# Where the stage barrier of a state-space layer stands, and where its running sums read from

## What was changed

The barrier that ends stage 1 moves from behind the twelve running sums to the point where `dt` is ready. `DTU` is formed in three pieces behind it. ScalarE copies each block of `dt`, by rows and turned, into PSUM banks as well (`place`), and each running sum takes its added operand from PSUM and its other operand from SBUF as before. The running sums go block by block and count up a semaphore, on which the weights and the first two decays wait. The first weights, turns and decays of stage 2 are woven between the three `place` calls.

```diff
+PLACES = ((0, 2), (4, 6), (0, 2))
 # GpSimd
-                pool.wait_ge(dt_ready, b + 1)
-                pool.wait_ge(u_ready, b * DB + DB)
-                nc.gpsimd.tensor_tensor(DTU.rearrange("p d t -> p (d t)"), DT.rearrange("p d t -> p (d t)"),
-                                        U.rearrange("p d t -> p (d t)"), ALU.mult)
                 stage_end(pool, b, 1)
+                def drive_input(d):
+                    nc.gpsimd.tensor_tensor(DTU[:, d, :], DT[:, d, :], U[:, d, :], ALU.mult).then_inc(dtu_ready, 1)
                 def numerator(u):
+                    if u % NS == 0:
+                        pool.wait_ge(dtu_ready, b * DB + (u // NS + 1))
...
+                drive_input(0)
                 numerator(0)
+                drive_input(1)
+                drive_input(2)
 # ScalarE
-                act.wait_ge(dt_ready, b + 1)
-                for i in range(DB):
-                    nc.scalar.activation(DTT[:, i, :].rearrange("p (w h) -> p w h", w=SIDE),
-                                         turned(DT[:, i, :]), ACT.Copy).then_inc(dt_turned, 1)
                 stage_end(act, b, 1)
+                def place(d):
+                    row, col = banks(PLACES[d][0]), banks(PLACES[d][1])
+                    if d == 2:
+                        act.wait_ge(s_ready, b * (4 * DB) + 2)
+                    nc.scalar.activation(row, DT[:, d, :], ACT.Copy).then_inc(dt_placed, 1)
+                    nc.scalar.activation(grid(DTT[:, d, :]), turned(DT[:, d, :]), ACT.Copy).then_inc(dt_placed, 1)
+                    act.wait_ge(dt_placed, b * (3 * DB) + (3 * d + 2))
+                    if d == 2:
+                        act.wait_ge(s_ready, b * (4 * DB) + 4)
+                    nc.scalar.activation(col, DTT[:, d, :], ACT.Copy).then_inc(dt_placed, 1)
                 def decays(u, c):
                     if u >= 1:
                         act.wait_ge(h_ready, b * (UNITS * 4) + (4 * u - 2 + 2 * c))
+                    else:
+                        act.wait_ge(s_ready, b * (4 * DB) + (10 + 2 * c))
...
                 def weights(u):
                     for k in (0, 2):
+                        if u % NS == 0:
+                            act.wait_ge(s_ready, b * (4 * DB) + (u // NS * 4 + k + 2))
...
+                place(0)
+                place(1)
                 weights(0)
+                turn(0)
+                place(2)
+                weights(1)
+                act.wait_ge(dt_placed, b * (3 * DB) + 3 * DB)
                 decays(0, 0)
-                turn(0)
                 for u in range(UNITS):
                     decays(u, 1)
-                    if u == 0:
-                        weights(1)
                     if u + 2 < UNITS:
                         weights(u + 2)
 # VectorE
-                dve.wait_ge(dt_ready, b + 1)
-                for k in range(4):
-                    for i in range(DB):
-                        if k == 2:
-                            dve.wait_ge(dt_turned, b * DB + (i + 1))
-                        src = (DT if k < 2 else DTT)[:, i, :]
-                        to = S[:, i, k, :]
+                stage_end(dve, b, 1)
+                for i in range(DB):
+                    for k in range(4):
+                        dve.wait_ge(dt_placed, b * (3 * DB) + (3 * i + (1 if k < 2 else 3)))
+                        src, a, to = (DT, DTT)[k // 2][:, i, :], banks(PLACES[i][k // 2]), S[:, i, k, :]
                         if k % 2:
-                            src, to = src[:, ::-1], to[:, ::-1]
-                        v.tensor_tensor_scan(to, src, src, 0.0, ALU.add, ALU.max)
-                stage_end(dve, b, 1)
+                            src, a, to = src[:, ::-1], a[:, ::-1], to[:, ::-1]
+                        v.tensor_tensor_scan(to, a, src, 0.0, ALU.add, ALU.max).then_inc(s_ready, 1)
```

More of the change, by code:

```diff
@@ L232, in build @@
         dt_ready = sem("dt_ready")
-        dt_turned = sem("dt_turned")
+        dt_placed = sem("dt_placed")
+        dtu_ready = sem("dtu_ready")
         s_ready = sem("s_ready")
```

## The program it belongs to

```python
dt = jax.nn.softplus(dt @ W_dt + b_dt)
A = -jnp.exp(A_log)
log_dA = jnp.einsum('bld,dn->bldn', dt, A)
dB_u = jnp.einsum('bld,bln->bldn', dt, B_mat) * u[..., None]
log_decay = jnp.cumsum(log_dA, axis=1)
decay = jnp.exp(log_decay)
h = decay * jnp.cumsum(dB_u / (decay + 1e-12), axis=1)
y = jnp.einsum('bldn,bln->bld', h, C_mat)
```

## Baseline

| what | us |
| --- | --- |
| median of three runs | 4691.87 (4689.80 to 4692.66) |
| the profiled execution's own time | 4694.65 |
| its span | 4692.9 |
| GpSimd busy, share of the span | 2828.5, 60% |
| VectorE busy, share of the span | 3306.7, 70% |
| ScalarE busy, share of the span | 2902.6, 62% |
| `dt` ready, first image (start of the running sums) | 95.53 |
| the last running sum of the first image ends (115.10 + 13.17) | 128.27 |
| first ScalarE instruction of stage 2, first image | 128.40 |
| first numerator on GpSimd, first image, after an idle time of 28.33 that a DMA ended | 132.63 |
| first scan over decay and drive, first image | 137.44 |

### Its profile

How to read it: one execution, slowest core, us unless ns; L and a number is a source line. 1 busy time by engine, 2 the same in 40 slices (tenths; PEclk the granted TensorE clock), 3 DMA queues, 4 the chain that set the end, 5 groups by cost and what they waited for, 6 DMA issues and landing times.

```text
span 4692.9 us, 30502 instructions
## 1 busy us (share of the span) xinstructions
PE 3639.4 (78%) x8528; PEld 1523.5 (32%) x8528; DVE 3306.7 (70%) x2096; ACT 2902.6 (62%) x2011; POOL 2828.5 (60%) x1392
## 2 busy tenths in 40 slices
PE   4688888889368888888937888788893788888888
PEld 1233333345123333334412333333441233333344
DVE  5888886176588888617658888861765888886176
ACT  3899974054399997405339999640533999963053
POOL 2899995120289999512029999951202999995120
PEclk7899999889689999988968999998996899998899
DMA  0222221000022222100002222200000222220000
GB/s 16 90 90 93 94 71 31 0 0 0 16 90 95 94 90 75 26 0 0 0 16 98 90 90 90 80 20 0 0 5 12 99 90 90 90 88 13 0 0 7
DMA packets 63254, 229.04 MB, mean 49 GB/s; under 512 B 8656, under 2 KB 9472, under 8 KB 61536
## 3 DMA queue, kind: packets, MB, share of 16 engines
q1 hardware_dynamic: 63072, 226.91, 14.5%
HBM read 223.21 MB, written 3.67 MB: 48 GB/s over the span
## 4 chain that ended last, share of the span: by engine, by line
PE 35%; POOL 35%; issue 14%; DVE 9%; DVEq 3%; ACT 2%; DMA 1%; POOLq 1%; SPq 0%
PE PS L941 35%; POOL ARENA L417 26%; POOL ARENA L403 9%; DVEq L306 3%; DVE PS L683 2%; DMA STREAM<-in_x 1%; PE PS L1157 1%; DVE ST L654 1%; DVE ARENA L912 1%; DVE ARENA L723 0%; DVE ARENA L869 0%; DVE ARENA L683 0%; DVE PS L681 0%; DVE ARENA L697 0%; DVE ARENA L698 0%
## 5 line engine op out<-in xcount | busy, mean ns | idle before, releaser
L941 PE MATMUL PS<-ARENA,IDENT 128*128 128x512 f32 x3872 | 1815.1, 610 | 690.6 <-DVE ARENA L748 404.5
L748 DVE TENSOR_TENSOR_SCAN ARENA<-PS,ARENA 128x1024 f32<-128x1024 f32 x768 | 1751.7, 2286 | 277.0 <-POOL ARENA L417 260.5
L417 POOL TENSOR_TENSOR ARENA<-ARENA 128x1024 f32<-128x1024 f32 x768 | 1797.2, 2411 | 0.3
L941 PE MATMUL PS<-ARENA 128*128 128x512 f32 (+8 forms) x3360 | 1381.0, 571 | 110.8 <-DVE ARENA L912 27.8
L941 PEld LDWEIGHTS PS<-ARENA,IDENT 128*128 128x128 f32 x3872 | 696.6, 190 | 1805.1 <-DVE ARENA L748 681.5
L941 PEld LDWEIGHTS PS<-ARENA 128*128 128x128 f32 (+5 forms) x3360 | 599.5, 184 | 882.5 <-issue 766.9
L550 ACT ACTIVATE ARENA<-ARENA,GCOL,A 128x2048 f32<-128x2048 f32 x384 | 783.2, 2088 | 2.4
L385 POOL TENSOR_TENSOR ARENA<-ARENA 96x1024 f32<-96x1024 f32 (+1 forms) x136 | 324.6, 2387 | 447.6 <-ACT ARENA L502 436.9
L541 ACT ACTIVATE ARENA<-ARENA 128x1024 f32<-128x1024 f32 x192 | 386.3, 2012 | 0.0
L550 ACT ACT_TABLE_LOAD x188 | 241.2, 1283 | 112.1 <-DVEq L306 108.8
L623 ACT ACTIVATE ARENA<-ARENA,A 128x4608 f32<-128x4608 f32 x48 | 197.8, 4136 | 176.6 <-PE PS L941 175.6
(11 more groups left out here) (123 smaller groups left out, 2473.0 us busy)
## 6 DMA issues: line engine op xcount, KB each, us to landing
ARENA<-bc_rows SPq DMA_DIRECT2D x288, 512.0 KB, 4.5
STREAM<-bc_rows SPq DMA_DIRECT2D x96, 512.0 KB, 3.5
STREAM<-in_x SPq DMA_DIRECT2D x8, 768.0 KB, 6.0
ARENA<-in_w SPq DMA_DIRECT2D x8, 576.0 KB, 8.8
ARENA<-in_ke SPq DMA_DIRECT2D x4, 1008.0 KB, 13.2
out_x<-STREAM SPq DMA_DIRECT2D x4, 768.0 KB, 4.3
ARENA<-in_wout SPq DMA_DIRECT2D x8, 288.0 KB, 10.5
ARENA<-in_win SPq DMA_DIRECT2D x4, 480.0 KB, 14.4
```

The costliest lines, as they stand in the source:

```text
L417: nc.gpsimd.tensor_tensor(slot, slot, by, ALU.mult).then_inc(drive_ready, 1)
L748: v.tensor_tensor_scan(w, a, w, 0.0, ALU.mult, ALU.add).then_inc(h_ready, 1)
L941: return nc.tensor.matmul(to, w, x, start=start, stop=stop)
```

## On the chip

New time over old: 0.9846, so faster.

The kernel took 4620.1 us (median of four runs, 4616.67 to 4627.02) against 4692.26 us (4689.8 to 4695.18, four runs) for the kernel before on the same chip. The ratio is 0.9846, with a 95% interval of 0.9831 to 0.9861: 72.2 us, or 1.5%, faster. The profiled execution took 4622.04 us, its span is 4620.1 us.

What follows compares the result with a forecast made beforehand. Stage 2 was taken as bound by GpSimd: the third drive of unit 1 moves from 153.5 to 135, 18.5 us an image, 74 for four. So 4691.9 - 74 = 4618 us, range 4598 to 4648.

Steps and rivals of the forecast that it cites:

- The mechanism: Start of stage 2: GpSimd does unit 0 and half of unit 1 under the running sums, gaining 18.5 us an image.
- GpSimd's arrival alone counts: Stage 2 loop: GpSimd runs its products without a gap, 0.3 us idle before 768, so when it reaches one counts.
- The sum: Start of stage 2: sums from 96.9 to 124, 10.9 us of ScalarE, third drive of unit 1 near 135.
- One reading: Running sums before the change: first six at 3.27 us each, against 2.30 for scans with one operand in PSUM.
- The way to a slower time: Running sums held up by ScalarE's copies and weights, 4.7 us each instead of 2.25: 4735 us; chance of slower 0.02.
- The wait left in front of the loop: GpSimd stops in unit 1: its turned numerator stands behind ScalarE's decays, which wait for the last sum.

## Looking back

### Why the prediction was right

The forecast was 4618 us in a range of 4598 to 4648; the time was 4620.1. The mechanism was right. That the two agree to 2 us is in part luck: the gain in the state-space loop was 3.4 us larger than forecast, and 5.8 us were lost outside it.

**The main cause.** Stage 2 goes through 48 units, and in each GpSimd makes one numerator and four products from it, the drives; the third and fourth need the numerator turned by ScalarE. GpSimd, which in the kernel before ran this stage without a gap once it had begun, now gets one and a half units done under the running sums. The third drive of unit 1 starts 38.6 us after `dt`, the input of the running sums, is ready in place of 57.9 us, and the rest of the loop takes 538.4 us as against 538.7 us before. That is 19.3 us in each of four images, 77.4 us in the span.

**That GpSimd's arrival alone counts was right.** The prediction rested on 0.3 us of idle time before 768 products. The loop behind the mark was 538.3 to 538.8 us in all images of the kernels before and after. With the drives kept from under the sums it stayed at 538.6 us and the kernel took 4667.6 us.

**The sum was right in its terms.** It had the sums start 1.4 us behind `dt` with a duration of 27 us, and then 10.9 us of ScalarE: a decay, two table loads, the weights of unit 2, another decay and a turn. Measured were 1.2 us, 26.3 us and 10.9 us (119.74 to 130.60 us). It gave 39.3 us from `dt` to the drive, the trace 38.6, so the gain was 77.4 us in place of 74.

**What hid the difference.** In the measured time 72.2 us of the 77.4 are left. In the profiled executions the work outside the state-space loop, which has the same instructions, took 2312.3 us in place of 2306.5. One interval of it was 7.9 us longer; in it the same 1,170 matmuls kept TensorE busy 466.6 us instead of 458.0, at a mean granted clock of 0.87 instead of 0.89. No run here shows why it was granted less. The same part took between 2303 and 2318 us in the six profiles of this study, and its three intervals between images between 572 and 583 us, a spread that the prediction could have allowed for. The change doesn't force a long interval: with all of it and one turn of ScalarE moved, the three took 574.2, 572.1 and 572.2 us. With one profile of each kernel, whether it has any part in it is open.

**The early barrier pays only with the sums from PSUM.** With the sums from PSUM but the barrier left behind them, the stretch from `dt` to the third drive of unit 1 was 52.5 us (4679.2 us in all). With the barrier early as well, but no drives under the sums, it was 50.8 us (4667.6 us). With them it was 38.6 us. So of 19.3 us an image, the faster sums are 5.4 us, the early barrier with its hidden load of the B row 1.7 us (the first drive came 4.2 us sooner, and 2.4 us of that went into a wait for the turned numerator of unit 1), and the drives made under the sums, with the weights that they need, 12.2 us. These shares hold in this order of adding the parts. With all of that but the sums reading SBUF twice, it was 63.0 us, and the kernel took 4721.7 us, slower than the 4693.3 us of the kernel before on the same chip.

**One reading was loose, though the number that came from it was right.** The prediction took 3.27 us for each of the first six sums with two SBUF operands, and 2.30 us for scans with one operand in PSUM. The first is a mean over two conditions, since GpSimd ran a product beside them only from 95.66 to 104.3 us. Taken one by one in the trace of the kernel before, VectorE's first three sums and GpSimd's product are:

```profile
95.53 2.29 DVE L723 TENSOR_TENSOR_SCAN ARENA<-ARENA 128x1024 f32<-128x1024 f32 x1
97.74 8.71 DVE L723 TENSOR_TENSOR_SCAN ARENA<-ARENA 128x1024 f32<-128x1024 f32 x1
106.37 2.26 DVE L723 TENSOR_TENSOR_SCAN ARENA<-ARENA 128x1024 f32<-128x1024 f32 x1
...
95.66 8.63 POOL L393 TENSOR_TENSOR ARENA<-ARENA 128x3072 f32<-128x3072 f32 x1 [50.88 <-DVE ARENA L698]
```

One sum bears the whole delay. It ends 2.2 us, its own length, after the product has ended at 104.29 us, so it looks to have stood still until then; the product in turn took 8.63 us where it took 6.69 beside sums from PSUM, longer by most of the first sum. Each seems to wait for the whole of the other's instruction. With products beside them throughout, in the run whose sums read SBUF twice, a sum took 4.3 us and so did a product, against 2.19 us and 2.3 us without the other. The way to a slower time that the prediction named was sums of 4.7 us each, a length for which it gave no row. That is close to what the sums take when both operands lie in SBUF, but GpSimd is what slows them and not ScalarE's copies. The six added copies of 1.0 us each and the weights left the sums at 2.19 us.

The Trainium skill, SBUF — State Buffer, section "Who interferes with whom", says that a VectorE instruction with two SBUF inputs contends with a GpSimd instruction that reads SBUF, and that one with at most one SBUF input, outside the modes that use both ports, does not. The traces agree: 4.3 us with both operands in SBUF, 2.19 us with one in PSUM, beside the same products. The page doesn't speak of this scan instruction, and by its rule alone the prediction would have come to the same sum.

**The wait left in front of the loop was foreseen, and moving one turn removes little of it.** GpSimd stops 8.4 us for the turned numerator of unit 1, which stands behind decays that wait for the last sum. ScalarE itself waits 1.9 us there and then works for 10.9 us. With that turn moved ahead of the decays the wait vanished, but one of 5.8 us came up a unit later, for the next turn. The stretch from `dt` to the last scan shrank by 2.4 of the 8.4 us. What holds GpSimd back there is the amount of work on ScalarE and not a wait of its own: it was busy 39.0 of the 39.3 us up to the end of that turn. VectorE, at 38.7 us, left nearly as little room.

### What to carry to other kernels

Where one engine runs a loop without gaps, count from which instruction on it is packed, and ask what it could do under the stage ahead; each microsecond by which that instruction comes earlier is a microsecond of the span, as long as the engines that feed the loop keep it packed from there on. Before overlapping VectorE with GpSimd, look at the operands: a scan with both in SBUF and a GpSimd product took 4.3 us each side by side, and one PSUM operand, at the price of a copy on ScalarE, took that away. Where a group's mean covers two conditions, read its instructions one by one: the 3.27 us were one sum of 8.7 us and five of 2.3. When the wait in front of the loop is removed, look for the next one before booking its whole length as a gain.

### What the runs showed that was not expected

The mean duration of a GpSimd drive in the page rose from 2411 to 2432 ns, and to 2453 ns in the run with the PSUM sums and the late barrier, which would be 16 to 32 us over 768 of them. No such time shows in the loop: it lasted 538.3 to 538.8 us an image in all three. The windows of the loop in the first image, kernel before and then kernel after, have the same length and the same busy time on GpSimd (the fifth pair of numbers behind the length).

```profile
153.50:692.30 538.80, 439.85 (x947) 169.58 (x948) 477.75 (x236) 491.41 (x319) 535.75 (x232) 1.00 0.26 88
```

```profile
130.80:669.20 538.40, 440.33 (x951) 170.06 (x949) 478.06 (x237) 491.56 (x319) 535.30 (x231) 1.00 0.26 87
```

Neighbouring instructions overlap slightly in these rows: in the kernel before, four drives at 153.54 us end at 162.89, after the next numerator has started at 162.82. Such a mean is a poor measure for a few per cent; the distance between marks is a better one.
